# Forty instead of seventy small matmuls in front, q's first raw halves stored as separate blocks, and new instruction orders on all engines

**Trace summary.** How to read it: one execution, slowest core, us unless ns; L and a number is a source line. 1 busy time by engine, 2 the same in 40 slices (tenths; PEclk the granted TensorE clock), 3 DMA queues, 4 the chain that set the end, 5 groups by cost and what they waited for, 6 DMA issues and landing times.

```text
span 174.1 us, 3101 instructions; the slowest of 8 cores (173.2 to 174.1 us)
## 1 busy us (share of the span) xinstructions
PE 167.0 (96%) x1110; PEld 153.8 (88%) x1110; DVE 103.5 (59%) x219; ACT 98.8 (57%) x182; POOL 115.1 (66%) x80
## 2 busy tenths in 40 slices
PE   5997999999999999999999999999999999999982
PEld 5996879999998988999988889999988999889971
DVE  2579976896667474876567543746711465312584
ACT  3388776698884147669645244787433459411231
POOL 5269999999998005557995023999996458960230
PEclk9999999999999999999999999999999999999999
DMA  6997306279926970798402643996343334300001
GB/s 136 286 277 233 112 2 188 80 239 209 228 46 190 305 187 4 169 211 210 128 9 64 171 106 83 211 211 216 113 108 76 72 77 137 120 0 0 0 4 60
DMA packets 13071, 22.97 MB, mean 132 GB/s; under 512 B 5632, under 2 KB 6656, under 8 KB 13056
## 3 DMA queue, kind: packets, MB, share of 16 engines
q1 hardware_dynamic: 13056, 22.77, 48.9%
HBM read 12.26 MB, written 0.28 MB: 72 GB/s over the span
## 4 chain that ended last, share of the span: by engine, by line
PE 88%; DVE 8%; ACT 1%; issue 1%; POOL 0%; DVEq 0%; POOLq 0%
PE ring L670 53%; PE scores L670 28%; PE scores L886 4%; PE ring L745 2%; DVE qk L1065 1%; DVE stats L1033 1%; DVE xT L1065 1%; DVE qT L1067 1%; DVE mask L994 1%; DVE own_norm L1105 1%; DVE acc L1098 1%; PE ring L875 1%; DVE shift L1043 1%; DVE mv L1037 0%; ACT ownT L979 0%
## 5 line engine op out<-in xcount | busy, mean ns | idle before, releaser
L560 POOL TENSOR_TENSOR pT<-pT 128x1024 fp32r<-128x1024 f32 (+1 forms) x20 | 46.6, 2352 | 29.8 <-ACT pT L919 29.8
L670 PE MATMUL scores<-xT,qk 128*128 128x512 f32 (+3 forms) x288 | 55.2, 344 | 0.2 <-ACT turn L911 0.2
L670 PE MATMUL ring<-pT,xn 128*128 128x512 f32 (+3 forms) x288 | 54.3, 344 | 0.0
L670 PEld LDWEIGHTS ring<-pT,xn 128*128 128x128 f32 x288 | 47.7, 188 | 6.4
L670 PEld LDWEIGHTS scores<-xT,qk 128*128 128x128 f32 x288 | 46.2, 189 | 5.3 <-issue 0.3
L1004 DVE CUSTOM_DVE_ANT_0 scores<-scores,mask 128x256 f32<-128x256 f32 (+7 forms) x32 | 24.4, 764 | 15.8 <-PE scores L670 15.1
L911 ACT ACTIVATE turn<-scores,negmax 128x256 f32<-128x256 f32 (+7 forms) x30 | 21.5, 719 | 19.6 <-DVE negmax L1004 19.3
L1065 DVE TENSOR_TENSOR uT<-ring,uT 128x512 fp32r<-128x512 f32 x16 | 11.0, 688 | 25.9 <-ACT uT L979 25.9
L1017 DVE STREAM_TRANSPOSE turn<-turn 128x768 f32<-128x768 f32 (+7 forms) x26 | 20.0, 780 | 7.4 <-ACT turn L911 7.2
L979 ACT ACTIVATE uT<-ring 128x512 fp32r<-128x512 f32 x16 | 9.5, 595 | 24.2 <-PE ring L670 24.1
L919 ACT ACTIVATE pT<-pT 128x1024 fp32r<-128x1024 f32 (+1 forms) x20 | 20.4, 1032 | 0.5 <-DMA pT<-turn 0.5
(11 more groups left out here) (111 smaller groups left out, 195.3 us busy)
## 6 DMA issues: line engine op xcount, KB each, us to landing
pT<-turn SPq DMA_DIRECT2D x48, 128.0 KB, 2.3
pT<-turn SPq DMA_DIRECT2D x48, 64.0 KB, 2.4
wv_raw<-in_stream SPq DMA_DIRECT2D x4, 512.0 KB, 3.9
wo_raw<-in_stream SPq DMA_DIRECT2D x4, 512.0 KB, 6.0
keys_raw<-inv_rows SPq DMA_DIRECT2D x4, 512.0 KB, 6.1
wq_raw<-in_stream SPq DMA_DIRECT2D x3, 512.0 KB, 6.6
wk_raw<-in_stream SPq DMA_DIRECT2D x3, 512.0 KB, 4.5
keys_raw<-in_stream SPq DMA_DIRECT2D x4, 256.0 KB, 5.2
```

The costliest lines, as they stand in the source:

```text
L560: pool.tensor_tensor(chunk(half, LO, c, G), f32(chunk(half, LO, c, G)), f32(chunk(half, HI, c, G)), ALU.subtract).then_inc(plo_ready, 1)
L670: mm = pe.matmul(dst, stationary(a), moving(m), start=(first and i == 0), stop=(last and i == len(kinds) - 1), skip_group_check=True)
```

**Old kernel.**

| | before |
|---|---|
| device time, median of 3 runs | 176.37 us (176.0 to 177.13) |
| the profiled execution's own time | 176.0 us |
| its span | 174.1 us (cores 173.2 to 174.1) |
| TensorE (PE) busy | 167.0 us, 96% |
| VectorE (DVE) busy | 103.5 us, 59% |
| ScalarE (ACT) busy | 98.8 us, 57% |
| GpSimd (POOL) busy | 115.1 us, 66% |
| the 70 warm products in front | 6.48 us |

**Reference program.**

```python
x = x + attention(layernorm(x))          # no gamma or beta here
x = x + ternary_ffn(layernorm(x, gamma, beta))

def attention(x):                        # x: (2, 1024, 256), 16 heads of 128
    q, k, v = (einsum('bsd,hed->bhse', x, W) for W in (W_Q, W_K, W_V))
    scores = einsum('bhse,bhme->bhsm', q, k) / sqrt(128)
    scores = where(causal, -1e9, scores)
    z = einsum('bhsm,bhme->bhse', softmax(scores), v)
    return einsum('bhse,hde->bsd', z, W_O)

def ternary_ffn(x):                      # weight: (256, 256)
    scale = mean(abs(weight))
    w = clip(round(weight / (scale + 1e-5)), -1, 1)
    return einsum('bsi,oi->bso', x, w) + bias
```

**Modification.** Five lists are new. `warm` goes from 70 to 40; key pair 0 takes the place of key pair 1 as the first one; the causal mask is made after the first statistics and no longer after all of the row work, and its positions are loaded second and no longer tenth; rows and weights of group 0 arrive in another order, and most later items are permuted too. The starts of the lists, and the place at which the last heads and the feed-forward meet:

```diff
 TENSOR
-    ("warm", 70), ("x", 4), ("warm", 7, 1), ("x", 1), ("q", 1, 0), ("q", 0, 0), ("qk", 3, 0), ("qk", 2, 0), ("x", 0),
-    ("qk", 0, 0), ("qk", 1, 0), ("x", 2), ("warm", 6, 2), ("x", 3), ("s", 1, 0), ("s", 5, 0), ("s", 7, 0),
+    ("warm", 40), ("x", 4), ("warm", 7, 1), ("x", 0), ("q", 0, 0), ("q", 1, 0), ("qk", 0, 0), ("qk", 1, 0),
+    ("qk", 2, 0), ("qk", 3, 0), ("x", 2), ("x", 1), ("x", 3), ("s", 1, 0), ("s", 5, 0), ("s", 7, 0), ("s", 6, 0),
...
-    ("o", 0, 2), ("z", 0, 3), ("z", 1, 3), ("o", 1, 2), ("o", 1, 3), ("bw",), ("xf", 1), ("o", 0, 3), ("ff", 1),
-    ("xf", 0), ("ff", 0),
+    ("o", 1, 2), ("z", 0, 3), ("z", 1, 3), ("o", 0, 2), ("o", 0, 3), ("bw",), ("xf", 0), ("o", 1, 3), ("ff", 0),
+    ("xf", 1), ("ff", 1),
 SCALAR
-    ("std", 4), ("std", 1), ("high", "q", 0, 1), ("x", 4), ("high", "q", 0, 0), ("x", 1), ("high", "k", 0, 1),
-    ("q", 1, 0), ("std", 0), ("q", 0, 0), ("std", 2), ("high", "k", 0, 0), ("qk", 3, 0), ("qk", 2, 0), ("std", 3),
+    ("std", 4), ("std", 0), ("high", "q", 0, 0), ("x", 4), ("high", "q", 0, 1), ("x", 0), ("high", "k", 0, 0),
+    ("std", 2), ("q", 0, 0), ("high", "k", 0, 1), ("q", 1, 0), ("std", 1), ("qk", 0, 0), ("qk", 1, 0), ("std", 3),
 VECTOR
-    ("stat", 4), ("stat", 1), ("rows", 4), ("rows", 1), ("x", 4), ("x", 1), ("stat", 0), ("stat", 2), ("rstd", 0),
-    ("q", 1, 0), ("q", 0, 0), ("rstd", 2), ("stat", 3), ("qk", 3, 0), ("qk", 2, 0), ("rstd", 3), ("x", 0),
-    ("qk", 0, 0), ("qk", 1, 0), ("x", 2), ("mask",), ("max", 1, 0), ("x", 3), ("max", 5, 0), ("flip", 5, 0),
+    ("stat", 4), ("mask",), ("stat", 0), ("rows", 4), ("rows", 0), ("stat", 2), ("x", 4), ("x", 0), ("stat", 1),
+    ("rstd", 2), ("q", 0, 0), ("stat", 3), ("rstd", 1), ("q", 1, 0), ("qk", 0, 0), ("rstd", 3), ("qk", 1, 0),
+    ("qk", 2, 0), ("qk", 3, 0), ("x", 2), ("x", 1), ("max", 1, 0), ("x", 3), ("max", 5, 0), ("flip", 5, 0),
 GPSIMD
-    ("clear", 1), ("low", "q", 0, 1), ("low", "q", 0, 0), ("low", "k", 0, 1), ("xnh", 1), ("rows", 0),
-    ("low", "k", 0, 0), ("rows", 2), ("rows", 3), ("xn", 1), ("xnh", 2), ("xn", 2), ("xnh", 0), ("low", "q", 1),
+    ("clear", 1), ("low", "q", 0, 0), ("low", "q", 0, 1), ("low", "k", 0, 0), ("rows", 2), ("low", "k", 0, 1),
+    ("rows", 1), ("rows", 3), ("xnh", 0), ("xnh", 1), ("xn", 0), ("xn", 1), ("low", "q", 1), ("low", "k", 1),
 SYNC
-    ("x", 4), ("x", 1), ("load", "q", 0, 1), ("load", "q", 0, 0), ("load", "k", 0, 1), ("x", 0), ("x", 2),
-    ("load", "k", 0, 0), ("x", 3), ("pos",), ("load", "v", 0), ("load", "o", 0), ("load", "q", 1), ("load", "k", 1),
+    ("x", 4), ("pos",), ("x", 0), ("load", "q", 0, 0), ("x", 2), ("load", "q", 0, 1), ("load", "k", 0, 0), ("x", 1),
+    ("load", "k", 0, 1), ("x", 3), ("load", "v", 0), ("load", "o", 0), ("load", "q", 1), ("load", "k", 1),
```

Group 0's q halves now lie one after the other in the raw tile, so that each partition's piece of a half is 2 KB and no longer two pieces of 1 KB. The load, the high and the low part all take the raw tile by the new helper:

```diff
+        def raw_part(which, pair):
+
+            if which == "q" and pair is not None:
+                return wq_raw[:, pair, :].rearrange("p (k c) -> p k c", k=KD)
+            return weight_part(RAW[which], which, pair)
...
-            raw = weight_part(RAW[which], which, pair)
+            raw = raw_part(which, pair)
...
-                raw, hi = (weight_part(ap, which, pair) for ap in (RAW[which], parts_of(which, G)[:, HI]))
+                raw, hi = raw_part(which, pair), weight_part(parts_of(which, G)[:, HI], which, pair)
```

More of the change, by code:

```diff
@@ L39 @@
 TENSOR = (
[14 rows of a table removed]
[14 rows of a table added]
 )
 SCALAR = (
[3 rows of a table removed]
[L59 to L72, removed]
[3 rows of a table removed]
[3 rows of a table added]
+    ("exp", 5, 0), ("high", "k", 1), ("exp", 7, 0), ("exp", 6, 0), ("q", 0, 1), ("exp", 2, 0), ("q", 1, 1),
@@ new lines @@
+    ("high", "q", 2), ("t", 1, 0), ("exp", 3, 0), ("t", 2, 0), ("exp", 4, 0), ("qk", 2, 1), ("exp", 0, 0),
+    ("qk", 3, 1), ("qk", 0, 1), ("qk", 1, 1), ("high", "k", 2), ("q", 1, 2), ("t", 0, 0), ("exp", 0, 1), ("q", 0, 2),
+    ("high", "q", 3), ("exp", 2, 1), ("hip", 1, 1, 0), ("exp", 3, 1), ("hip", 1, 0, 0), ("u", 0, 1, 0),
+    ("exp", 1, 1), ("hip", 1, 2, 0), ("u", 0, 0, 0), ("exp", 4, 1), ("hip", 1, 3, 0), ("exp", 5, 1), ("exp", 7, 1),
+    ("qk", 1, 2), ("exp", 6, 1), ("u", 1, 1, 0), ("qk", 3, 2), ("qk", 2, 2), ("hip", 0, 0, 1), ("qk", 0, 2),
@@ new lines @@
+    ("hip", 0, 1, 1), ("high", "k", 3), ("u", 1, 0, 0), ("exp", 3, 2), ("exp", 2, 2), ("zhi", 1, 0),
+    ("high", "v", 1), ("exp", 0, 2), ("hip", 1, 0, 1), ("u", 0, 1, 1), ("zhi", 0, 0), ("exp", 1, 2),
+    ("hip", 1, 2, 1), ("hip", 1, 3, 1), ("exp", 5, 2), ("hip", 1, 1, 1), ("u", 0, 0, 1), ("exp", 6, 2), ("q", 0, 3),
+    ("q", 1, 3), ("exp", 4, 2), ("u", 1, 1, 1), ("hip", 0, 1, 2), ("hip", 0, 0, 2), ("exp", 7, 2), ("u", 1, 0, 1),
+    ("qk", 1, 3), ("qk", 0, 3), ("qk", 3, 3), ("qk", 2, 3), ("high", "o", 1), ("exp", 1, 3), ("hip", 1, 3, 2),
@@ new lines @@
+    ("zhi", 1, 1), ("exp", 3, 3), ("hip", 1, 0, 2), ("zhi", 0, 1), ("high", "v", 2), ("hip", 1, 1, 2), ("exp", 2, 3),
+    ("exp", 0, 3), ("hip", 1, 2, 2), ("u", 0, 0, 2), ("u", 0, 1, 2), ("exp", 5, 3), ("u", 1, 0, 2), ("exp", 4, 3),
+    ("hip", 0, 0, 3), ("hip", 0, 1, 3), ("u", 1, 1, 2), ("exp", 7, 3), ("exp", 6, 3), ("high", "o", 2), ("t", 9, 3),
+    ("t", 8, 3), ("t", 7, 3), ("hip", 1, 1, 3), ("zhi", 1, 2), ("t", 6, 3), ("hip", 1, 0, 3), ("zhi", 0, 2),
+    ("u", 0, 0, 3), ("high", "v", 3), ("high", "o", 3), ("u", 1, 0, 3), ("u", 1, 1, 3), ("u", 0, 1, 3),
@@ L76 @@
+    ("zhi", 0, 3), ("zhi", 1, 3), ("xf", 0), ("std", 5), ("xf", 1), ("std", 6),
 )
 VECTOR = (
-    ("stat", 4), ("stat", 1), ("rows", 4), ("rows", 1), ("x", 4), ("x", 1), ("stat", 0), ("stat", 2), ("rstd", 0),
-    ("q", 1, 0), ("q", 0, 0), ("rstd", 2), ("stat", 3), ("qk", 3, 0), ("qk", 2, 0), ("rstd", 3), ("x", 0),
-    ("qk", 0, 0), ("qk", 1, 0), ("x", 2), ("mask",), ("max", 1, 0), ("x", 3), ("max", 5, 0), ("flip", 5, 0),
-    ("max", 7, 0), ("max", 6, 0), ("flip", 7, 0), ("max", 0, 0), ("q", 0, 1), ("flip", 6, 0), ("max", 3, 0),
@@ L82 @@
[L82 to L91, removed]
@@ L92 @@
-    ("max", 1, 3), ("flip", 1, 3), ("max", 3, 3), ("max", 2, 3), ("u", 0, 1, 2), ("flip", 3, 3), ("flip", 2, 3),
-    ("wsum",), ("max", 0, 3), ("u", 0, 0, 2), ("flip", 0, 3), ("max", 5, 3), ("max", 4, 3), ("flip", 5, 3),
[5 rows of a table removed]
+    ("stat", 4), ("mask",), ("stat", 0), ("rows", 4), ("rows", 0), ("stat", 2), ("x", 4), ("x", 0), ("stat", 1),
+    ("rstd", 2), ("q", 0, 0), ("stat", 3), ("rstd", 1), ("q", 1, 0), ("qk", 0, 0), ("rstd", 3), ("qk", 1, 0),
+    ("qk", 2, 0), ("qk", 3, 0), ("x", 2), ("x", 1), ("max", 1, 0), ("x", 3), ("max", 5, 0), ("flip", 5, 0),
@@ new lines @@
+    ("max", 7, 0), ("max", 6, 0), ("flip", 7, 0), ("max", 2, 0), ("q", 0, 1), ("flip", 6, 0), ("q", 1, 1),
+    ("max", 3, 0), ("t", 1, 0), ("max", 4, 0), ("t", 2, 0), ("max", 0, 0), ("flip", 4, 0), ("qk", 2, 1),
+    ("qk", 3, 1), ("qk", 0, 1), ("qk", 1, 1), ("inv", 0), ("wabs",), ("max", 0, 1), ("q", 1, 2), ("t", 0, 0),
+    ("flip", 0, 1), ("q", 0, 2), ("max", 2, 1), ("max", 3, 1), ("flip", 2, 1), ("flip", 3, 1), ("max", 1, 1),
+    ("u", 0, 1, 0), ("max", 4, 1), ("flip", 1, 1), ("u", 0, 0, 0), ("flip", 4, 1), ("max", 5, 1), ("max", 7, 1),
@@ new lines @@
+    ("flip", 5, 1), ("flip", 7, 1), ("qk", 1, 2), ("max", 6, 1), ("flip", 6, 1), ("inv", 1), ("u", 1, 1, 0),
+    ("qk", 3, 2), ("qk", 2, 2), ("qk", 0, 2), ("u", 1, 0, 0), ("max", 3, 2), ("max", 2, 2), ("flip", 3, 2),
+    ("z", 1, 0), ("flip", 2, 2), ("z", 0, 0), ("max", 0, 2), ("zlo", 1, 0), ("flip", 0, 2), ("max", 1, 2),
+    ("u", 0, 1, 1), ("flip", 1, 2), ("max", 5, 2), ("max", 6, 2), ("flip", 5, 2), ("u", 0, 0, 1), ("flip", 6, 2),
+    ("q", 0, 3), ("q", 1, 3), ("max", 4, 2), ("flip", 4, 2), ("u", 1, 1, 1), ("max", 7, 2), ("flip", 7, 2),
@@ L99 @@
+    ("inv", 2), ("u", 1, 0, 1), ("qk", 1, 3), ("qk", 0, 3), ("qk", 3, 3), ("qk", 2, 3), ("o", 0), ("max", 1, 3),
+    ("z", 1, 1), ("flip", 1, 3), ("max", 3, 3), ("z", 0, 1), ("flip", 3, 3), ("max", 2, 3), ("max", 0, 3),
+    ("zlo", 0, 1), ("flip", 2, 3), ("flip", 0, 3), ("u", 0, 0, 2), ("max", 5, 3), ("u", 0, 1, 2), ("flip", 5, 3),
+    ("u", 1, 0, 2), ("max", 4, 3), ("flip", 4, 3), ("u", 1, 1, 2), ("wsum",), ("max", 7, 3), ("max", 6, 3),
[4 rows of a table added]
 )
 GPSIMD = (
-    ("clear", 1), ("low", "q", 0, 1), ("low", "q", 0, 0), ("low", "k", 0, 1), ("xnh", 1), ("rows", 0),
@@ new lines @@
+    ("xnh", 2), ("xn", 2), ("xnh", 3), ("xn", 3), ("low", "q", 2), ("low", "v", 0), ("split", "o", 0),
+    ("low", "k", 2), ("clear", 0), ("low", "q", 3), ("lop", 1, 1, 0), ("lop", 1, 0, 0), ("lop", 1, 2, 0),
+    ("lop", 1, 3, 0), ("beta",), ("lop", 0, 0, 1), ("lop", 0, 1, 1), ("low", "k", 3), ("low", "v", 1),
+    ("lop", 1, 0, 1), ("lop", 1, 2, 1), ("lop", 1, 3, 1), ("lop", 1, 1, 1), ("zlo", 0, 0), ("lop", 0, 1, 2),
+    ("lop", 0, 0, 2), ("low", "o", 1), ("lop", 1, 3, 2), ("lop", 1, 0, 2), ("lop", 1, 1, 2), ("lop", 1, 2, 2),
@@ L111 @@
+    ("zlo", 1, 1), ("low", "v", 2), ("lop", 0, 0, 3), ("lop", 0, 1, 3), ("tern",), ("low", "o", 2), ("lop", 1, 1, 3),
```

(25 more changed lines are left out.)

**Forecast.** The prediction took TensorE to bound the kernel from 22.09 us until the feed-forward, leaving gains only in front: -1.0 (earlier transposes) - 0.3 (stalls) + 0.2 (new gaps) = -1.1 us, so 176.37 becomes 175.3 us, range 173.9 to 177.2 us.

**Outcome.** About level: a run takes 0.36% more time than it did.

| | before | changed kernel |
|---|---|---|
| device time, median of 16 runs each | 176.15 us | 176.84 us |
| ratio to before, 95% interval | 1 | 1.0036 (1.0020 to 1.0051) |
| the profiled execution's own time, its span | 176.0, 174.1 us | 177.73, 175.3 us |
| TensorE busy | 167.0 us | 166.5 us |
| first score product, over the cores | 18.2 to 18.9 us | 18.4 to 20.7 us |

The kernel got slower by 0.36%. Two of the changed kernel's 16 executions (194.0 and 195.9 us) ran in a slower state, with a lower granted clock on some cores, and the ratio leaves them out; the median of the other 14 is 176.75 us. The last two rows split the loss: after the first score product the new orders win at least 0.4 us, on each of the 8 cores; before it more is lost than that.

What follows compares the result with a forecast made beforehand.

Steps and rivals of the forecast that it cites:

- TensorE alone bounds the rest: From 22.09 us until the feed-forward TensorE runs almost without a break; no work removed, 0.2 us lost in new small gaps.
- The mask, 1.1 us: In front on VectorE, the mask stands ahead of second statistics and own rows, moving these rows to about 7.3 us.
- The first transposes start 1.0 us earlier: In front on TensorE, with forty warm products ending near 6 us, first transposes start about 1.0 us before 8.35 us.
- TensorE's stalls before 22 us: Mask leaves the first maximum and fills VectorE's 2.58 us idle time; stalls of 1.4 us shrink by perhaps 0.3.
- The contiguous q half: Load of q in front: it only shortens a transfer that already landed in time, worth 0.
- The way to slower: TensorE stays at the slower pace after forty products and idle time; q products and transposes take twice as long, near 178.2 us.
- The likeliest case: The main forecast for the whole kernel: own rows at about 7.3 us, time 175.3 us.

**Why the prediction was wrong.**

The prediction was 175.3 us, faster by 1.1 us, with a range from 173.9 to 177.2. The time was 176.84 us, inside the range, but slower than before by 0.36% (0.20% to 0.51%), so its direction was wrong.

**The main cause** of the measured outcome is the load of the positions, put second in the queue, ahead of the first key rows, in a kernel with only forty warm products. Of two variants with forty products and a late mask that differ in nothing else, the one with positions second took 1.0049 of the time before and the one with positions fifth 0.9954, which is 1% or 1.7 us. With positions second the statistics of the first key rows start at 6.0 to 6.9 us, in place of 4.4 to 5.3 us for the key rows that came second before; VectorE, which goes through its list in order, holds the own rows, whose own statistics begin at 3.3 to 4.5 us, behind them until 7.6 to 8.6 us. TensorE, its forty products done at 6.1 to 6.3 us, idles for 1.4 to 2.5 us, and does the transposes and q products partly at its lower pace.

It takes both. With positions second but seventy products the kernel took 0.9980 (0.9955 to 1.0004) of the time before, though its own rows were as late, at 6.7 to 8.7 us; with seventy products and positions and mask late it took 0.9997 (0.9971 to 1.0024). So with seventy products the early load cost nothing that these runs can tell. About 1 us of the loss (1.0036 against 0.9980) hangs on the warm products that were taken out, which gave TensorE the longer idle time and the lower pace.

One core stands apart. On the slowest core of the profiled execution the chain of waits in front goes through the second q half, which took 8.90 us from issue to landing, and its first score product came at 20.7 us; the next latest core, without such a wait, had it at 20.0 us. Whether the new order of the loads makes such a late q half more frequent was not isolated.

Point by point:

- *TensorE alone bounds the rest; nothing is won there, and 0.2 us is lost in new gaps.* That it bounds the rest held. The size was off: the stretch from the first score product to the last accumulation went from 152.4 us (152.8 on one core) to 151.9 to 152.0 us. About 0.2 us of that is TensorE's one wait for the first exponential, seen before and gone after. Where the other 0.2 us went was not isolated.
- *The mask, 1.1 us, moves the own rows from 6.08 to about 7.3 us.* This is the step that failed. The mask took 0.25 us, in VectorE's waiting time, and when it alone was put back late, the kernel was no faster (177.31 us). The own rows came at 7.6 to 8.6 us since the statistics ahead of them waited 0.9 to 2.2 us for the first key rows, a wait to which the prediction gave nothing. I had read the duration of an operation on the chain and not asked what its input, loaded earlier, would push back. The 1.1 us itself misled: in its new place the same operation on the same shape took 0.25 us.
- *The first transposes start 1.0 us earlier than at 8.35.* They started at 7.7 to 8.6 us, against 7.2 to 8.2 us before, so later. The forty products did end near 6 us, at 6.1 to 6.3.
- *TensorE's stalls before 22 us, 1.4 us in all, shrink by 0.3 us, since the mask leaves the first maximum and fills VectorE's idle time of 2.58 us.* On core 5 the stalls behind the start of the transposes fell from 1.4 to about 0.1 us, but products at the lower pace filled a part of them (4.2 us for 24 q products in place of 3.15), and an idle time of 2.3 us came ahead of the transposes. The reading was off as well: the idle time of 2.58 us lay behind the own rows, from 6.9 to 9.5 us, and the mask was moved to a place ahead of them.
- *The contiguous q half brings nothing.* With the q half put back as two pieces of 1 KB, and nothing else, the time was 176.48 us, with an interval (1.0000 to 1.0045) that overlaps the changed kernel's. Nothing measurable, as predicted, though a few tenths of a microsecond could hide in it.
- *The way to slower: the pace stays low through idle time and q products, 178.2 us.* This happened, at well under that size: 0.7 us slower in place of 1.8. (Twice the time for the q products and eight transposes would add 3.15 + 1.2 us to 175.3, which is 179.7 and not 178.2 us.) The q products took 3.6 to 4.6 us on seven cores (the eighth also waited for its q half) against 3.1 to 3.5 before, and on core 7 the granted clock read 0.50, the level of 1.2 GHz, from 10 to 12 us after 2 us of idling. With seventy products and all else as changed the time was 175.53 us, 0.9980. The likeliest case had the own rows at 7.3 us, so a gap of about 1 us behind the forty products; the late landing made it 1.4 to 2.5 us. In the kernel before with forty products, where the gap was under 1 us, four transposes still took up to 1.01 us in place of 0.61, so the lower pace does not need the long gap; but there the time did not change (176.21 us).

The Trainium skill, in TensorE: Matmul & The Clock Gate, section "What's actually happening", says that "the default state is throttled, and activity releases the throttle". The traces agree: after forty products and 2.18 us of idle time core 0 took 1.11 us for four transposes, and after seventy products and 0.50 us of idle time 0.66 us.

Seventy or forty products is therefore no question by itself. With the key rows late, forty cost about 1 us against seventy (1.0036 against 0.9980). With the key rows early, forty are better by 0.7 us (0.9954 against 0.9997). On the kernel before they made no difference (1.0000): the core with the latest first scores then waited for k weights and key rows instead. The change cut the filler and at the same time lengthened what it filled.

What stays open: why the positions, only 64.5 KB, hold the key rows back by about 1.6 us (6.0 to 6.9 us in place of 4.4 to 5.3). The traffic of the whole core, in slices of 0.2 us over the first 8 us, shows a pause in both kernels. Before, core 5 (busy tenths of the 16 DMA engines, then GB/s):

```profile
DMA  0000000039179999899980048999199999999989
GB/s 0 0 0 0 0 0 0 0 51 174 20 215 358 420 297 297 348 384 236 123 26 0 0 169 317 369 307 190 72 358 379 379 343 384 348 328 328 297 307 389
```

The changed kernel, core 5:

```profile
DMA  0000000005964899999999906119039955999999
GB/s 0 0 0 0 0 0 0 0 0 51 123 82 184 343 369 308 337 367 410 256 123 41 20 0 31 61 41 51 20 123 379 246 174 205 328 338 338 307 317 276
```

The traffic drops to nearly nothing at 4.0 us before and at 4.2 us after, and is back at 4.6 us before but only at about 5.8 us after. On this core the statistics of the second transfer's key rows start at 4.4 us before, and those of the third's at 6.8 us with the change, so the one lands before the traffic is back and the other after it. But the pause does not explain all of it: on core 3 of the changed kernel the traffic was below 100 GB/s for only 0.4 us around 4 us, and its first key rows were awaited until 6.9 us all the same. What makes the pause, and whether rows of 516 bytes or the place alone lengthen it, was not tried. A pointer, no more: the Trainium skill, in DMA: Bandwidth & Descriptors, section "Why a DMA increments its semaphore by 16 and not by 1", says that a transfer runs on up to 16 DMA engines that finish independently and that its landing counts them all; by that a slow few would be enough, and no run here separates the engines.

**What to carry to other kernels.**

Before a load is moved forward, see which transfer it pushes back, and what stands behind that transfer's user in an in-order list: here 64.5 KB for an operation of 0.25 us cost 1.7 us with forty warm products, and nothing measurable with seventy. Filler in front of a compute engine is sized by when the first real operands land on the slowest core, so change it last, after the loads are fixed, and measure it again when they move. When a metric is the slowest of eight cores, compare the latest core's first real product and not a typical one: with forty products in the kernel before the best core came 1.2 us sooner than any before, and the time did not change.

**What the runs showed of the hardware that was not expected.**

- The same mask operation took 1.13 us on VectorE at 19.54 us in the kernel before, beside a busy GpSimd, and 0.25 us at 5.46 us in the changed one, with GpSimd idle. Its end follows GpSimd's. In the kernel before it ended 0.09 us after the GpSimd instruction that started beside it (core 5; start us, us):

```profile
19.53 1.05 POOL L576 TENSOR_TENSOR xn<-keys_raw,consts 128x512 fp32r<-128x512 f32 x1
19.54 1.13 DVE L994 TENSOR_SCALAR mask<-positions 128x128 bf16<-128x128 f32 x1
```

In all 40 core records of these eight kernels in which a GpSimd instruction was running during the mask, the mask ended 0.07 to 0.09 us after such an instruction, whether it took 0.31 or 1.34 us itself; in the 24 others it took 0.25 or 0.26 us. So the 1.1 us of the mask was not a price that moves with it. No run took the GpSimd instruction away alone. On core 7 of the changed kernel `shift` for 128x2 values varied too, between 0.15 and 1.00 us; that was not compared in this way.
- The start of the faster pace differs from core to core in one execution: in the kernel before, core 0 had 13 records of products in the half microsecond from 5.0 us, while core 5 had 8 there and reached 12 only from 7.0 us. The seventy products took 5.49 us on one and 6.48 us on the other.
- The granted clock can read 1.00 while the pace is the lower one: core 0 of the changed kernel recorded 1.00 from 8 to 14 us and took 1.11 us for the transposes that others did in 0.66. In 14 runs of the changed kernel 26 of 112 cores had a mean of 0.999 or more, and in 9 of the 14 such a core was the slowest. A granted clock of 1.00 in front is not proof of the full pace; the durations are.
